# Order of the sixteen large products of a coupled oscillator step: activation half outside, column half inside

### What is the reference?

```
def derivative(q, p, drive, coupling, bias):
    dq = q - q ** 3 / 3.0 - p + drive + tanh(q) @ coupling.T + bias
    dp = EPSILON * (q + ALPHA - BETA * p)
    return dq, dp
# x: (16, 256, 512); q and p start as cond (16, 512)
# each of the 256 time steps is one Runge-Kutta step of four slopes with DT = 0.01,
# then q and p are clipped to +-20; the output is x + the trace of q
```

### Which lines change?

Before, the large products ran column half by column half: all eight of column half 0, then all eight of column half 1. After, the first activation half is multiplied into both column halves, and then the second one. The wait on `tl_ready[1]` stands ahead of the ninth large product instead of the fifth; `coupled[0]` is raised by the twelfth instead of the eighth, and `coupled[1]` by the sixteenth, as before. The products are the same.

```diff
-                for jh in range(2):
-                    for kh in range(2):
-                        if jh == 0:
-                            pe.wait_ge(tl_ready[kh], n + 1)
+                for kh in range(2):
+                    pe.wait_ge(tl_ready[kh], n + 1)
+                    for jh in range(2):
                         for j in range(jh * HJ, (jh + 1) * HJ):
                             for k in range(kh * HJ, (kh + 1) * HJ):
                                 last = large(n, j, k)
-                    last.then_inc(coupled[jh], 1)
+                        if kh == 1:
+                            last.then_inc(coupled[jh], 1)
```

### What did one profiled run look like?

One profiled execution on the slowest core, in us unless ns is written; L12 is line 12 of the kernel. 1 busy time (PEld: TensorE's weight loads), 2 busy tenths in 40 slices (PEclk: granted clock), 3 DMA queues, 4 the chain that ended last, 5 costly groups with the idle time before them and its releaser, 6 DMA issues.

```text
span 1805.3 us, 96829 instructions
## 1 busy us (share of the span) xinstructions
PE 1159.4 (64%) x33045; PEld 1015.4 (56%) x33045; DVE 1508.6 (84%) x11686; ACT 1170.0 (65%) x7809; POOL 1088.3 (60%) x3589
## 2 busy tenths in 40 slices
PE   4666666666666666666666666666666666666665
PEld 3555555555555555555555555555555555555554
DVE  7888888888888888888888888888888888888887
ACT  3666666666666666666666666666666666666665
POOL 3656665656666666666666666665656666656664
DMA  1000000000000000000000000000000000000000
GB/s 43 3 15 15 15 15 3 15 15 15 15 8 10 15 15 15 15 3 15 15 15 15 4 15 15 15 15 15 3 15 15 15 15 4 15 15 15 9 9 9
DMA packets 9765, 24.05 MB, mean 13 GB/s; under 512 B 548, under 2 KB 552, under 8 KB 9272
## 3 DMA queue, kind: packets, MB, share of 16 engines
q1 hardware_dynamic: 9272, 17.86, 3.8%
HBM read 9.47 MB, written 8.39 MB: 10 GB/s over the span
## 4 chain that ended last, share of the span: by engine, by line
DVE 55%; ACT 32%; issue 11%; DVEq 1%; PE 0%; DMA 0%; POOL 0%; POOLq 0%
ACT t_hilo L279 14%; DVE t_hilo L439 11%; DVE pre L454 9%; DVE rough L463 8%; ACT tf_ps L282 5%; DVE q_all L434 5%; DVE tf_ps L448 4%; DVE v L458 4%; DVE q_raw L473 3%; ACT q_ps L286 3%; DVE x L458 3%; ACT q_r L274 3%; DVE base L458 2%; DVE tf_ps L446 2%; DVE t_lo_top L439 1%
## 5 line engine op out<-in xcount | busy, mean ns | idle before, releaser
L219 PE MATMUL g_ps<-t_hilo,w_lo 128*128 128x16 f16 x16384 | 590.8, 174 | 621.0 <-ACT t_hilo L279 371.4
L219 PEld LDWEIGHTS g_ps<-t_hilo,w_lo 128*128 128x128 f16 x16384 | 523.2, 104 | 749.4 <-ACT t_hilo L279 743.6
L224 PE MATMUL g_ps<-t_hilo,w_hi 128*128 128x32 f16 x16384 | 611.4, 188 | 1.2 <-DVE t_lo_top L439 0.5
L279 ACT ACTIVATE t_hilo<-rough 128x32 f16<-128x32 f32 x2048 | 393.7, 225 | 319.6 <-DVE rough L463 298.4
L224 PEld LDWEIGHTS g_ps<-t_hilo,w_hi 128*128 128x128 f16 x16384 | 519.5, 104 | 15.6 <-DVE t_lo_top L439 1.1
L439 DVE CUSTOM_DVE_ANT_1 t_hilo<-tf_ps,t_hilo 128x32 f16<-128x32 f32 x2048 | 309.3, 187 | 122.5 <-ACT tf_ps L282 53.0
L463 DVE SCALAR_TENSOR_TENSOR rough<-g_ps,pre 128x32 f32<-128x32 f32 x2048 | 337.3, 187 | 49.6 <-issue 4.7
L338 POOL TENSOR_TENSOR b_r<-b,q_r 128x64 f32<-128x64 f32 x256 | 81.4, 318 | 362.7 <-ACT q_r L274 362.7
L454 DVE SCALAR_TENSOR_TENSOR pre<-tf_ps,base 128x64 f32<-128x64 f32 x1024 | 227.5, 222 | 46.8 <-DVE base L458 0.9
L473 DVE SCALAR_TENSOR_TENSOR q_ps<-g_ps,rough 128x32 f32<-128x32 f32 x1536 | 236.6, 197 | 15.7 <-issue 6.1
L282 ACT ACTIVATE tf_ps<-q_ps 128x32 f32<-128x32 f32 x1536 | 211.0, 181 | 9.3 <-DVE q_ps L473 5.6
(11 more groups left out here) (74 smaller groups left out, 1911.0 us busy)
## 6 DMA issues: line engine op xcount, KB each, us to landing
x_nat<-in_x SPq DMA_DIRECT2D x32, 256.0 KB
out<-y_nat SPq DMA_DIRECT2D x32, 256.0 KB
c_nat<-in_L_cond_coupling SPq DMA_DIRECT2D x1, 1024.0 KB, 5.8
cond_nat<-in_cond SPq DMA_DIRECT2D x1, 32.0 KB, 5.5
bias_nat<-in_L_cond_bias SPq DMA_DIRECT2D x1, 2.0 KB
```

What stands on the lines that cost most here:

```text
L219: return pe.matmul(g_ps[j // HJ][:, j % HJ, 1, :], w_lo[:, k, j * P:(j + 1) * P], t_hilo[n % 2][:, k, 0, :], start=(j % HJ == 0 and k == 0 ...
L224: return pe.matmul(g_ps[j // HJ][:, j % HJ, :, :], w_hi[:, k, j * P:(j + 1) * P], t_hilo[n % 2][:, k, :, :], start=False, stop=(k == J - 1 ...
L279: act.activation(t_hi(n, h), half(rough, h), ACT.Tanh, scale=one_over_s).then_inc(th_ready[h], 1)
```

### How fast was the old version?

| | |
|---|---|
| time, median of 3 runs (lowest to highest) | 1806.86 us (1806.69 to 1807.5) |
| the profiled execution: its own time / its span | 1807.33 us / 1805.3 us |
| granted TensorE clock | 1.0 |
| busy: TensorE / VectorE / ScalarE / GpSimd | 64% / 84% / 65% / 60% |
| chain that ended last: VectorE / ScalarE / issue / TensorE | 55% / 32% / 11% / 0% |

### What happened to the run time?

New time over old: 1.0015, so close to no change.

| | before | after |
|---|---|---|
| time, median (lowest to highest) | 1806.79 us (1805.44 to 1807.64), 20 runs | 1809.37 us (1808.71 to 1810.56), 20 runs |
| ratio to before, 95% interval | | 1.0015 (1.0008 to 1.0022) |
| the profiled execution: its own time / its span | 1807.33 / 1805.3 us | 1809.22 / 1807.2 us |
| granted TensorE clock | 1.0 | 1.0 |

The change costs 2.6 us (by the interval 1.4 to 4.0 us); if all of it fell into the 256 steps, that would be 10 ns in each. The groups of the page after that answer to the large products and to their neighbours on the chain (busy us, mean ns of one; then idle us before them) are these.

A forecast was written before the change was run, and what follows sets the result against it. The kernel was taken as a chain of short operations across engines; most of coupled[0]'s 0.11 us delay falls in a gap, and a leak of 256 x 0.01 = about 2 us remains: 1808.5 us forecast, range 1802 to 1820 us.

The forecast's parts named there:

- most of the delay would fall into a gap: Second slope: second tanh waits for the unmoved second rough, q comes after; most of 0.11 us is absorbed.
- the small rest: What may leak past the gap over 256 steps: 256 x 0.01 = about 2 us, 10 us at most.
- most likely within 0.2% of before: Whole kernel: chance 0.49 within 0.2%, against 0.13 faster and 0.38 slower by over 0.2%.
- the first rough would go back by about 0.11 us in the second slope while the second stayed: Second slope: first rough goes from 900.69 to about 900.80 us; second still starts at 900.90 us.
- in the fourth slope the later raise still comes ahead of need: Fourth slope: VectorE sets the pace after pre; coupled[0] still comes about 0.1 us ahead of need.
- the way of the leak: First tanh ends about 901.25 us, after q's first half (901.20 us); small products slip 0.02 to 0.04 us.
- the third slope would be like the second: Third slope, assumed like the second: first rough goes back, second stays, most of 0.11 us falls in a gap.
- a slope that absorbs a part: The slope after the leak may absorb part of the 0.02 to 0.04 us; 0.01 us a step was counted.
- The size: Leak over the loop: 256 x 0.01 = about 2 us, 10 us at most.
- The strongest way to a faster kernel: Second and third slopes: each 0.01 us TensorE regains gives back 5 us, so 1801 us; over 0.2% faster, chance 0.13.

The follow-up runs named there:

- both ways cut: Second slope's first half of q and third slope's first high tanh read pre instead of rough: old order 1807.54 us, new order 1808.62 us.

### Why was the prediction right, and where a step of it missed?

The main cause of the measured outcome: the first half of rough (q with the large products' share, from which the next high tanh is made) waits for the twelfth instead of the eighth large product. With the products in their old order and only that raise moved, the kernel took 1810.19 against 1807.3 us, +2.9 us; the change itself gives 1809.37 against 1806.79 us, +2.6 us. The order of the products had no part in it that shows. That most of the delay would fall into a gap was right; that the small rest came out near the forecast was in part luck, as the way of that rest was wrong.

- The forecast was 1808.5 us (1802 to 1820 us), most likely within 0.2% of before; measured 1809.37 us, +0.15%.
- That the first rough would go back by about 0.11 us in the second slope while the second stayed: it moved by 93 ns, the second by 1 ns. The pair now takes 0.30 instead of 0.41 us.
- That in the fourth slope the later raise still comes ahead of need: right. Rough starts 0.03 us behind the end of pre in both kernels. The prediction put the lead there at about 0.1 us; with one product every 0.027 us, from which it worked, it comes to about 0.17 us. The first slope, which the prediction did not name, is like it: its first rough doesn't move (1428 ns in both, on the scale of the averages).
- The step that failed was the way of the leak. The prediction said that q "comes after" the second tanh's rough and so rests in the gap, and that the first high tanh, ending later, would hold back the small products by 0.02 to 0.04 us. But the first half of q reads the first rough and waits until it is written. Start to start that takes 225 ns (the median of the slopes where nothing else holds q). Before there were 320 ns between them in the second slope, after 237 ns in the mean and 225 ns in the median, so the slack was gone and q moved by 10 ns. With q's first half computed without the first rough, and so without that wait, and the high tanh as late as in the changed kernel, the small products came within 2 ns of the old order with the same edit: the high tanh's end never held them.
- A second way was missed: ScalarE runs the two high tanh and then the full tanh in order, 136 and 119 ns apart at the closest (medians). The second high tanh started 28 ns later, and the full tanh 12 ns. With q freed alone the full tanh was still 14 ns late and the two orders 2.35 us apart; with the high tanh freed too, 1 ns and 1.08 us. The high tanh was not freed alone; that the way by q would then be enough follows from the distances only.
- That the third slope would be like the second missed as well. There q waits for ScalarE's q_r, which reads the q that is to be overwritten and starts 1 to 2 ns later than before, so of 12 to 13 ns that reach that slope about 5 ns leave it. The prediction's allowance for a slope that absorbs a part covered this.
- The size: 256 x 0.01 us is 2.6 us, where the prediction wrote about 2 us and then forecast 1.6 us above before. The 0.01 us was a cut of 0.02 to 0.04 us that had been taken from the wrong way. It compares with 4.8 ns a step, 1.2 us, in the loop of the two traces and 2.6 us between the medians.
- The strongest way to a faster kernel, TensorE no longer waiting for the second remainder, brought nothing: the large products' span shrinks by about 7 ns in the first slope, where pre ends the wait, and not at all in the second. With the old waits and only the late raise the loss was the same.

How near the edge lay was seen by going on: with both halves of rough waiting for product 16 the kernel took 1857.45 against 1807.3 us, +50 us. The first four products of delay cost 2.9 us on the same chip, the next four 47 us.

Two things are not settled. With both ways cut about 1 us between the orders is left, which no run took apart. And the loop accounts for only a part of the loss: it is 1.2 us longer in the trace after, and 2.6 us lie between the medians. A further 0.7 us between the two traces arises ahead of the loop, where GpSimd starts its reduction 0.84 instead of 0.14 us behind VectorE. In eight traces of different kernels that gap lies between 0.14 and 1.63 us, so some of the measured difference may be of that origin and not of the late raise; only more traces of one kernel could tell. Runs of one kernel spread over 2 us.

The Trainium skill, VectorE: DVE Perf Modes, The DRAIN you can't avoid, warns that a VectorE instruction that reads what the one before it wrote needs a semaphore between them, and reports that in a chain of eight tensor_copy a semaphore after each cost nothing extra. The first half agrees with how this kernel is written; the second does not carry over to its short tiles: two halves of rough start about 0.11 us apart with no such wait between them, and a half of q starts 225 ns behind the rough that it waits for. As the second half of rough stands between the two, most of the 225 ns would pass anyway: with the wait taken out it was 215 ns (median), so the wait itself adds 10 ns here.

### What carries over to other kernels?

Where two halves leave a producer one after the other, look at the gap between their consumers before moving the first signal: the gap is the slack, here 0.1 us, and the cost is nearly nothing inside it (2.6 us in all) and in full beyond it (47 us for the next four products). Count everybody who waits for the first half, those further down the same queue as well; if two ways end at the same time, taking one away gives little back (here the orders stayed 2.35 us apart). And a fall of busy time from halves that come to overlap is no gain.

### What did the runs show of the hardware?

- On VectorE a wait for the result of an earlier instruction on the same engine costs a start-to-start distance of 225 ns (median) for 128 x 32 in fp32, where one instruction is 190 ns long; without it two instructions start 0.11 us apart, and three, as here, 215 ns from the first to the third. The Trainium skill, Perfetto Trace Analysis, Per-engine timelines, says that the reported end is when the writes have been acknowledged and that the semaphore spreads after it; the 35 ns between the end and the next start agree with that.
- From the last product waited for to the start of rough there were 0.09 us in the chain of the changed kernel (901.92 to 902.01 us), and 0.11 us where both halves waited for product 16 (904.72 to 904.83 us).
- Sixteen products in the new order, going to the other bank after every four, took 0.59 us, as with eight to a bank.
